# First batch of a fused MoE and attention kernel: x in four loads, transposes into a second pair of PSUM banks, counting and placing behind the second gate/up product

### What is the reference?

```python
xn = _layernorm(x)
s = attention(xn)                                   # 16 heads of 32
scores = sigmoid(xn @ router_w.T); sc = scores + e_bias
gs = top_k(sc.reshape(T, 8, 4), 2)[0].sum(-1)       # keep the best 3 groups of 8
topk_idx = top_k(masked, 4)[1]                      # 4 experts per token
topk_w = take(scores, topk_idx); topk_w = topk_w / (topk_w.sum(-1) + 1e-20) * 2.5
# tokens are sorted by expert; an expert takes at most 160 of them
pos = arange(T * 4) - group_start[e_sorted]; valid = pos < 160
Y = einsum(silu(Xp @ W_gate) * (Xp @ W_up), W_down)
shared = silu(xn @ shared_gate.T) * (xn @ shared_up.T) @ shared_down.T
return x + s * silu(scatter_add(Y * w) + shared)
```

### What was edited?

x of batch 0 comes in four loads of 128 tokens, each with a semaphore of its own, in place of one load; each of the four statistics waits for its own. As this load no longer counts on `x_loaded[0]`, later waits there count one less. The second pair of the prologue's transposes goes to `gu[1]`, without a wait for `xlo` of the first pair; ScalarE and VectorE take it ahead of the second part of the gate and up weights. In batch 0, `prefix`, `weigh` and `place_tokens` move behind the second gate/up product and the second pair of transposes of batch 1.

```diff
     def sync(sp):
-        sp.dma_start(xin[0][:], x_v[0]).then_inc(x_loaded[0], 16)
+        for t in range(TT):
+            sp.dma_start(xin[0][:, t], x_v[0, :, t]).then_inc(x_first[t], 16)
...
         gate_up_high(0)
         xhi(0, 0, 0)
+        xhi(0, 0, 1, gu[1])
         gate_up_high(1)
-        xhi(0, 0, 1)
...
-            dve.wait_ge(x_loaded[buf], 16 * loads)
+            first = isinstance(m, int) and m == 0
+            if not first:
+                dve.wait_ge(x_loaded[buf], 16 * loads)
             for t in range(TT):
+                if first:
+                    dve.wait_ge(x_first[t], 16)
                 last = dve.bn_stats(stats[:, t, :], xin[buf][:, t, :])
...
         gate_up_low(0)
         xlo(0, 0, 0)
+        xlo(0, 0, 1, gu[1])
         gate_up_low(1)
-        xlo(0, 0, 1)
...
-            weigh(n)
+            first = isinstance(n, int) and n == 0
+            if not first:
+                weigh(n)
             if not exists(n, 1):
                 place_tokens(n)
             hidden(0)
             hid_low(0)
             if exists(n, 1):
                 xlo(n + 1, d, 0)
+            if exists(n, 1) and not first:
                 place_tokens(n)
             hidden(1)
             hid_low(1)
             if exists(n, 1):
                 xlo(n + 1, d, 1)
+            if first:
+                weigh(n)
+                place_tokens(n)
...
             if exists(n, 2):
-                statistics(n + 2, c, i + 2)
+                statistics(n + 2, c, i + 2 - (1 - u))
...
         transposes(0, 0, 0)
-        pe.wait_ge(xlo_done, 1)
-        transposes(0, 0, 1)
+        transposes(0, 0, 1, gu[1])
...
                 transposes(n + 1, d, 0)
-                prefix(n)
+                if not first:
+                    prefix(n)
             gate_up(1)
             if exists(n, 1):
                 pe.wait_ge(xlo_done, 2 * n + 3)
                 transposes(n + 1, d, 1)
+            if first:
+                prefix(n)
             pe.wait_ge(hid_done, MT * n + 1)
             gate_up(2)
```

More of the change, by code:

```diff
@@ L134, in tokens_stage @@
     table_set = sem("a_table_set")
+    x_first = [sem(f"a_x_first{i}") for i in range(TT)]
     x_loaded = [sem(f"a_x_loaded{i}") for i in range(2)]
@@ L285, in std_of, with xhi @@
             act.activation(std[:], var_eps[:], ACT.Sqrt).then_inc(std_ready, 1)
-        def xhi(m, buf, pair):
+        def xhi(m, buf, pair, turned=tp):
             act.wait_ge(tr_done, 2 * m + pair + 1)
-            act.activation(xT_hi[buf][:, 2 * pair:2 * pair + 2, :], tp[:], ACT.Copy).then_inc(xhi_done, 1)
+            act.activation(xT_hi[buf][:, 2 * pair:2 * pair + 2, :], turned[:], ACT.Copy).then_inc(xhi_done, 1)
         def gate_up_high(k):
@@ L388, in normalise, with xlo @@
             last.then_inc(ln_done, 1)
-        def xlo(m, buf, pair):
+        def xlo(m, buf, pair, turned=tp):
             dve.wait_ge(xhi_done, 2 * m + pair + 1)
-            dve.tensor_tensor(xT_lo[buf][:, 2 * pair:2 * pair + 2, :], tp[:],
+            dve.tensor_tensor(xT_lo[buf][:, 2 * pair:2 * pair + 2, :], turned[:],
                               xT_hi[buf][:, 2 * pair:2 * pair + 2, :].bitcast(F32), ALU.subtract
@@ L501, in place_tokens @@
             step(dve.tensor_scalar(token_f[:], token_f[:], float(S), None, ALU.add))
-        statistics(0, 0, 1)
+        statistics(0, 0, 0)
         normalise(0, 0, 0)
@@ L564, in tensor, with transposes @@
     def tensor(pe):
-        def transposes(m, buf, pair):
+        def transposes(m, buf, pair, turned=tp):
             for k in range(2 * pair, 2 * pair + 2):
                 for t in range(TT):
-                    last = pe.transpose(tp[:, k % 2, t * P:(t + 1) * P], xn[buf][:, t, k * P:(k + 1) * P], ident[:])
+                    last = pe.transpose(turned[:, k % 2, t * P:(t + 1) * P], xn[buf][:, t, k * P:(k + 1) * P], ident[:])
             last.then_inc(tr_done, 1)
```

### What does the profiler show before the change?

One profiled execution on the slowest core, in us unless ns is written; L12 is line 12 of the kernel. 1 busy time (PEld: TensorE's weight loads), 2 busy tenths in 40 slices (PEclk: granted clock), 3 DMA queues, 4 the chain that ended last, 5 costly groups with the idle time before them and its releaser, 6 DMA issues.

```text
span 1517.3 us, 23337 instructions
## 1 busy us (share of the span) xinstructions
PE 1441.3 (95%) x7524; PEld 1157.9 (76%) x7524; DVE 1005.4 (66%) x1674; ACT 935.5 (62%) x1281; POOL 980.5 (65%) x590
## 2 busy tenths in 40 slices
PE   4999999998999999898999999999999999999986
PEld 3777777777888888766777777777778778778754
DVE  6866666532343222587788788788787787787785
ACT  3433334323564444377878868878777778778775
POOL 1444444445566664377778688688687787787785
PEclk9999999999999999999999999999999999999998
DMA  8244444617999996426446346356346347256243
GB/s 282 108 167 167 167 166 166 264 61 250 339 335 312 276 284 165 83 53 161 87 93 172 75 126 159 64 128 149 73 111 167 62 131 154 49 149 136 59 150 84
DMA packets 106366, 234.61 MB, mean 155 GB/s; under 512 B 19632, under 2 KB 20656, under 8 KB 101952
## 3 DMA queue, kind: packets, MB, share of 16 engines
q1 hardware_dynamic: 87344, 203.29, 45.6%
q0 software_dynamic: 18960, 30.52, 10.1%
HBM read 120.98 MB, written 61.97 MB: 121 GB/s over the span
## 4 chain that ended last, share of the span: by engine, by line
PE 83%; DVE 7%; issue 3%; ACT 3%; DMA 2%; POOL 1%; SPq 0%; POOLq 0%; DVEq 0%; ACTq 0%
PE pv L1571 13%; PE aux L1163 11%; PE gu L617 10%; PE gup L906 9%; PE mx L1549 7%; PE sc L1560 7%; PE yp L921 6%; PE aux L1173 6%; PE tp L647 5%; PE aux L1584 4%; PE tpe L894 2%; DVE neg_max L1432 2%; ACT probs L1290 1%; DVE p_hi L1395 1%; PE lgT L577 1%
## 5 line engine op out<-in xcount | busy, mean ns | idle before, releaser
L1509 POOL TENSOR_TENSOR p_lo<-probs,p_hi 128x1024 fp32r<-128x1024 f32 x256 | 623.0, 2435 | 205.8 <-DVE p_hi L1395 127.8
L1290 ACT ACTIVATE probs<-sc 128x1024 f32<-128x1024 f32 x256 | 261.8, 1023 | 115.8 <-PE sc L1560 111.6
L1432 DVE TENSOR_REDUCE neg_max<-mx 128x2 f32<-128x1024 f32 x256 | 311.3, 1216 | 11.6 <-PE mx L1549 9.8
L1395 DVE CAST p_hi<-probs 128x1024 fp32r<-128x1024 f32 x144 | 133.2, 925 | 115.3 <-ACT probs L1290 112.2
L1571 PE MATMUL pv<-p_hi,v_cols 128*96 128x512 f32 x512 | 203.8, 398 | 4.3 <-POOL p_lo L1509 4.1
L1571 PE MATMUL pv<-p_lo,v_cols 128*96 128x512 f32 x512 | 202.4, 395 | 0.0
L1549 PE MATMUL mx<-k_stack,q_stack 96*128 96x512 f32 x512 | 165.5, 404 | 10.5 <-DVE neg_max L1432 9.7
L1560 PE MATMUL sc<-q_stack,k_stack 98*128 98x512 f32 x512 | 166.0, 405 | 8.8 <-ACT probs L1290 6.1
L275 POOL DMA_INDIRECT slot_table<-entry,slot_no x128 | 128.3, 1002 | 43.4 <-issue 43.4
L788 POOL DMA_INDIRECT acc_rows<-ys,tokens x64 | 94.8, 1482 | 89.7 <-ACT ys L852 65.4
L906 PEld LDWEIGHTS gup<-xt,raw_gu 128*128 128x128 f32 x1024 | 144.0, 197 | 5.6 <-issue 2.2
(11 more groups left out here) (196 smaller groups left out, 3046.0 us busy)
## 6 DMA issues: line engine op xcount, KB each, us to landing
raw_gu<-in_W_gate_dram SPq DMA_DIRECT2D x32, 512.0 KB, 5.2
raw_gu<-in_W_up_dram SPq DMA_DIRECT2D x32, 512.0 KB, 8.0
raw_dn<-in_W_down_dram SPq DMA_DIRECT2D x32, 512.0 KB, 8.9
q_stack<-q_hi SPq DMA_DIRECT2D x128, 128.0 KB, 3.2
k_stack<-k_hi SPq DMA_DIRECT2D x128, 128.0 KB, 3.1
xT_hi<-xT SPq DMA_DIRECT2D x9, 1024.0 KB, 4.9
xT_lo<-xT SPq DMA_DIRECT2D x9, 1024.0 KB, 8.9
xin<-in_x_dram SPq DMA_DIRECT2D x8, 1024.0 KB, 8.5
```

The lines of the kernel that those rows point to most:

```text
L1290: act.activation(probs[pair][:], sc[:], ACT.Exp, scale=SCALE).then_inc(exp_done, 1)
L1395: dve.tensor_copy(p_hi[pair][:], probs[pair][:]).then_inc(phi_done[pair], 1)
L1432: dve.tensor_reduce(neg_max[h // 2][:, h % 2, 2 * tp:2 * tp + 2], mx[:], AX.X, ALU.max, negate=True).then_inc(mx_read, 1)
L1509: pool.tensor_tensor(p_lo[pair][:], probs[pair][:], p_hi[pair][:].bitcast(F32), ALU.subtract).then_inc(plo_done, 1)
```

### What were the times without the change?

| | before |
|---|---|
| median of 3 runs | 1520.17 us |
| range | 1520.14 to 1520.81 us |
| profiled execution | 1518.99 us |
| its span in the trace | 1517.3 us |
| TensorE busy | 1441.3 us (95%) |
| VectorE busy | 1005.4 us (66%) |
| ScalarE busy | 935.5 us (62%) |
| GpSimd busy | 980.5 us (65%) |

### What did the forecast say?

A serial chain of loads, VectorE, ScalarE and TensorE was taken to pace the first batch, with TensorE busy afterwards. Savings of 1.8 and 2.4 us make 4.2, less 1.5 gives 2.7 us gained: 1517.4 us, range 1515.5 to 1519.4.

### Faster or slower?

About level: a run takes 0.18% less time than it did.

The changed kernel takes 1517.5 us (median of 17 runs, 1515.65 to 1520.15); the kernel before, on the same chip, took 1521.07 us (17 runs, 1518.94 to 1522.56). The ratio is 0.9982, with a 95% interval of 0.9975 to 0.9989: about 2.7 us less (1521.07 x 0.0018), at most 3.8 and at least 1.7. The two medians lie 3.6 us apart, which is inside that interval; in what follows the ratio is used.

What follows compares the result with a forecast made beforehand.

Steps and rivals of the forecast that it cites:

- The load of x: First batch's statistics: with four loads only the last statistic, about 0.6 us, stays behind the last quarter, saving 1.8 us.
- The second transposes: First batch: they run while ScalarE and VectorE turn the first pair, saving 2.4 us, about eight transposes and the xT_lo wait.
- The removed wait for the chosen experts: First batch: TensorE's 4.37 us wait goes, gaining almost nothing, as the down product waits for hid_lo from VectorE.
- The low clock in the down product: First batch: a low-clock stretch of some 1.5 us, before in a gate/up product, now probably falls on the path.
- The wait ahead of the down product: First batch: TensorE arrives some 3.6 us earlier and waits about 4.5 us instead of 0.93 before that product.
- The shift reaches the end nearly whole: After the first batch TensorE is busy almost without a break, so that batch's shift should reach the kernel's end.

### Why was the prediction right, and where a step missed?

The main cause of the measured 2.7 us is the earlier start of the first batch (its first logits begin 4.32 us earlier), less a loss that the reordering brings. With the start's two parts alone (x in four loads, second transposes in unused banks, old order) the kernel took 0.9973 of the time before, about 4.1 us less. The reordering alone took 1.0014, about 2.1 us more. The whole change took 0.9982. The predicted time was 1517.4 us, a gain of 2.7 us; the measured median is 1517.5 us. That the times agree to 0.1 us is luck: the kernel before took 1521.07 us in this comparison and not the 1520.17 us that the prediction started from, the two medians lie 3.6 us apart, and the terms below missed in both directions. The two parts of the start were not run apart, so their sizes come from the profiles alone.

- **The load of x, predicted 1.8 us.** The first transposes began at 10.89 us instead of 12.57 us: 1.68 us. The condition of this term held almost exactly: the last of the four loads landed at 7.00 us, the one load at 6.91 us, and one statistic of 0.69 us was left to do then.
- **The second transposes, predicted 2.4 us.** From the first transposes to the first logits it took 8.70 us before (12.57 to 21.27) and 6.06 us after (10.89 to 16.95): 2.64 us. The prediction explained its 2.4 us as eight transposes and the wait for the low part of x ahead of them. In the kernel before these are 1.97 and 2.37 us, 4.3 us together. Only the wait went away; the transposes are still on the path, right behind the first eight, so the size was right with a wrong reason. Both terms together are 4.32 us against a forecast of 4.2 us.
- **The removed wait for the chosen experts, predicted to give almost nothing.** Right: VectorE's chain up to the down weights' low parts kept its length in the two profiles (12.84 and 12.98 us), and with batch 2's statistics moved out of that chain the wait ahead of the down product vanished. With the old order TensorE waited 6.04 us for the chosen experts, and the second batch still came 5.04 us early.
- **The low clock in the down product, predicted to cost 1.5 us.** The mechanism was right. With the reordering alone the down product followed a wait of 3.11 us, the granted clock was 0.50, and its first 18 products took 7.06 us. With 14 products put into that wait the clock stayed at 1.00, they took 4.28 us, and the ratio went from 1.0014 to 0.9999. The size is not one number: the changed kernel's own profile has no slow product there after 3.28 us of waiting, and a second execution of the same first batch (a kernel that differs in the experts stage alone) has eight at 0.63 us after 4.13 us, with 5.96 us for the 18. The ratios with and without the reordering, 0.9982 and 0.9973, would make it about 1.4 us on the average, but their intervals overlap, so the 1.5 us is not shown for the whole change. The low clock also struck where the prediction did not have it: with the reordering alone the transposes of batch 1 took 1.97 us instead of 1.04 us after a wait of 3.96 us, and VectorE's chain, which waits for them, was 13.72 us long instead of 12.84 us.
- **The wait ahead of the down product, predicted 4.5 us.** It was 3.28 us in the profile of the changed kernel, and 4.13 us in the second execution of the same first batch. The step that failed is that TensorE would just arrive 3.6 us earlier. It met another wait first, 2.32 us in the one and 3.96 us in the other, for the low part of x ahead of batch 1's second transposes. In the first of the two it then ran the third gate/up product in part at 0.63 us a piece.
- **The shift reaches the end nearly whole.** True within the tokens stage (a lead of 4.06 us at the second batch, 4.0 us at its end). In the two profiles the lead then fell to 2.4 us, as the first expert's products ran at the low clock for longer (7.41 against 5.96 us). By the end of the span 1.4 us were left. In six more kernels with the same instructions there, five of them with the same wait of about 6 us, the first expert's products took between 6.27 and 7.59 us, so the 5.96 us of the kernel before is the shortest of eight. This looks like a difference between executions; as the kernel before has only one profile, it is not shown that the change has no part in it. Whether the slow products can be avoided stays open: 44 transposes in that wait did not hold the clock. The gain of 4.1 us with the start alone, against a start predicted to bring 4.2 us, is what speaks for the shift reaching the end.

### What carries over to other kernels?

Removing a wait of TensorE is worth something only if the next wait on its path does not grow by as much; here another engine's chain was at least as long either way (12.84 us before, 12.98 to 13.74 us with the reordering). A wait that is moved can then cost more than where it was: in the kernel before, the slow products behind the wait of 4.37 us were free, as TensorE waited again for 0.93 us later; directly ahead of the product that sets the pace, 18 products took 7.06 us instead of 4.37 us, and that was lost time. A single profile can miss or overstate such a clock effect by 1 to 3 us, so look at several before a lead of that size is credited to code.

### What was not expected of the hardware?

- Waits of similar length had different consequences. After 2.32 us in the changed kernel eight transposes still took 1.22 us, near the 1.04 us of full clock, and then five products took 0.63 us each at 0.50 of the clock; after 3.28 us in the same execution the products ran at 1.00, and after 3.11 us in the reordering alone 13 products took 0.63 to 0.76 us each.
- 14 products that filled a wait of over 3 us left the clock at 1.00 for what followed. 44 transposes in the wait for the gathered rows, 5.02 us long together, ran at 1.00 themselves, but the clock was 0.50 from 345 us on, about 3 us after their end; between lay a wait of 1.21 us, eight more transposes and a wait of 0.94 us. Only the 14 products left no wait behind them, so the two do not show whether the kind of work or the gap made the difference.
- Four loads of 256 KB landed in a median of 3.8 us each, and the queue took 1.82 us to issue them; the one load of 1,024 KB had landed 6.0 us after its issue began. The last quarter was there at 7.00 us and the one load at 6.91 us, so the split cost 0.09 us at its end.
